# An audio tower with routed experts: a fifth early up product, the sigmoid moved into the early shared stage, and two weight copies behind early gates

**Trace summary.** How to read it: one execution, slowest core, us unless ns; L and a number is a source line. 1 busy time by engine, 2 the same in 40 slices (tenths; PEclk the granted TensorE clock), 3 DMA queues, 4 the chain that set the end, 5 groups by cost and what they waited for, 6 DMA issues and landing times.

```text
span 231.9 us, 6120 instructions
## 1 busy us (share of the span) xinstructions
PE 209.9 (90%) x1811; PEld 204.4 (88%) x1811; DVE 174.0 (75%) x800; ACT 110.5 (48%) x401; POOL 99.7 (43%) x124
## 2 busy tenths in 40 slices
PE   1989999999999999996997999999999999989820
PEld 1879999999999999984996999999999999989710
DVE  0476798989898988788846687777777777625995
ACT  2334564646465656456136555555555555532100
POOL 6000015444545454557600366666666666650000
PEclk9999999999999999999799999999999999999995
DMA  4499794010111111111313343333333321108845
GB/s 125 92 221 223 219 320 123 28 47 23 39 36 38 36 41 35 38 47 48 104 52 79 91 109 101 84 103 85 99 92 87 88 61 48 38 3 277 277 105 123
DMA packets 37216, 22.52 MB, mean 97 GB/s; under 512 B 16485, under 2 KB 35567, under 8 KB 37184
## 3 DMA queue, kind: packets, MB, share of 16 engines
q1 hardware_dynamic: 31712, 14.82, 24.7%
q0 software_dynamic: 3168, 6.13, 8.1%
q10 hardware_dynamic: 2304, 1.19, 1.9%
HBM read 13.88 MB, written 8.70 MB: 97 GB/s over the span
## 4 chain that ended last, share of the span: by engine, by line
PE 84%; DVE 9%; issue 2%; DMA 2%; ACT 1%; ACTq 1%; DVEq 0%
PE tok_ps L623 11%; PE tok_ps L486 10%; PE y_ps L623 10%; PE uT_ps L632 5%; PE n_ps L632 5%; PE y_ps L506 5%; PE V_ps L451 5%; PE V_ps L453 4%; PE V_ps L464 3%; DVE h_all L967 3%; PE V_ps L563 2%; PE xtok_ps L441 2%; PE V_ps L459 2%; PE y_ps L507 2%; PE xsT_ps L434 2%; DVE h_all L971 2%
## 5 line engine op out<-in xcount | busy, mean ns | idle before, releaser
L395 POOL DMA_INDIRECT routed<-send,slot_all x46 | 44.2, 961 | 66.5 <-ACT send L697 31.1
L400 POOL DMA_INDIRECT results<-yo,xg x53 | 52.0, 981 | 39.6 <-issue 24.0
L940 DVE COPY w_now<-w_all 128x768 f32 x53 | 39.0, 737 | 0.2 <-issue 0.2
L623 PE MATMUL tok_ps<-xgT,w_now 128*128 128x128 f32 x216 | 28.7, 276 | 0.8 <-DVE w_now L940 0.8
L651 ACT ACTIVATE XT<-V_ps 128x128 f32<-128x128 f32 x46 | 12.8, 277 | 32.3 <-PE V_ps L464 23.9
L623 PE MATMUL y_ps<-xgT,w_now 128*128 128x128 f32 x208 | 27.5, 275 | 0.0
L623 PEld LDWEIGHTS tok_ps<-xgT,w_now 128*128 128x128 f32 x216 | 26.3, 192 | 1.0 <-ACT xgT L651 1.0
L486 PE MATMUL tok_ps<-wT,xT 128*128 128x128 f32 x184 | 26.7, 289 | 0.0
L623 PEld LDWEIGHTS y_ps<-xgT,w_now 128*128 128x128 f32 x208 | 25.3, 192 | 0.0
L486 PEld LDWEIGHTS tok_ps<-wT,xT 128*128 128x128 f32 x184 | 23.3, 198 | 0.0
L862 DVE TENSOR_TENSOR hid<-act_h,tok_ps 128x256 f32<-128x256 f32 x30 | 12.6, 421 | 11.2 <-ACT act_h L731 9.8
(11 more groups left out here) (172 smaller groups left out, 512.0 us busy)
## 6 DMA issues: line engine op xcount, KB each, us to landing
xg<-routed SPq DMA_DIRECT2D x53, 66.0 KB, 1.9
xin<-in_x_dram SPq DMA_DIRECT2D x16, 128.0 KB, 3.0
w_all<-in_L_ffn_w_dram SPq DMA_DIRECT2D x2, 1024.0 KB, 8.0
xin<-results SPq DMA_DIRECT2D x5, 384.0 KB, 4.9
w_all<-in_L_ffn_w_dram SPq DMA_DIRECT2D x2, 512.0 KB, 10.4
xin<-results SPq DMA_DIRECT2D x2, 512.0 KB, 6.6
results<-yo,xg POOLq DMA_INDIRECT x53, 2.3
routed<-send,slot_all POOLq DMA_INDIRECT x46, 2.3
```

What stands on the lines that cost most here:

```text
L395: pool.indirect_dma_start(out=routed, out_offset=bass.IndirectOffsetOnAxis(ap=slot_all[:, k, j:j + 1], axis=0), in_=send[:, k, j, :], in_o ...
L400: pool.indirect_dma_start(out=results, out_offset=bass.IndirectOffsetOnAxis(ap=xg[:, k % XR, D:D + 1].bitcast(I32), axis=0), in_=yo[:, k % ...
L623: ins = pe.matmul(up_ps[t.index % 2][:, q * P:(q + 1) * P], w_now[:, t.index % 3, q * P:(q + 1) * P], xgT[:, t.index % 4, :], start=True, ...
L940: dve.tensor_copy(w_now[:, k % 3, :], w_all[:, bass.ds(expert(k, words), 1), :].rearrange("p a h -> p (a h)")).then_inc(S.w_placed, 1)
```

**Timings so far.**

| What | Value |
|---|---|
| Time, median of 3 runs (lowest to highest) | 234.58 us (233.6 to 235.38) |
| Time of the profiled execution | 233.68 us |
| Span of the profiled execution | 231.9 us |
| TensorE matmul busy | 209.9 us (90%) |
| VectorE busy | 174.0 us (75%) |
| ScalarE busy | 110.5 us (48%) |
| Mean granted TensorE clock | 0.979 |
| Read of a tile of routed rows (66 KB), issue to landing, median | 1.9 us |
| Last tower count to first expert up product, starts in the chain | 109.32 to 126.90 us |

**Reference program.**

```python
h = tok(x)                                      # patches @ W.T + b
h = h + attn(layernorm(h), ...)                 # a linear recurrence over steps, normalised per head
h = h + ffn(layernorm(h), ...)

def ffn(x, gate_w, biases, w1, w3, w2, sw1, sw3, sw2):   # DIM 128, HID 256, E 8, K 2
    xt = x.reshape(-1, 128)
    shared = silu(xt @ sw1) * (xt @ sw3) @ sw2
    scores = xt @ gate_w.T
    _, idx = top_k(scores + biases, 2)
    topv, _ = top_k(scores, 2)
    p = sigmoid(topv)
    p = p / sum(p, axis=-1, keepdims=True)
    h = silu(einsum('td,edh->eth', xt, w1)) * einsum('td,edh->eth', xt, w3)
    y = einsum('eth,ehd->etd', h, w2)
    comb = einsum('tk,tke->te', p, one_hot(idx, 8))
    return einsum('te,etd->td', comb, y) + shared
```

**Modification.** A fifth bank (`xsT_bank`) joins the four that the early up products use. The fifth up product is issued between the last logits (`drain_step(TILES + 6)`) and the last counts (`drain_step(TILES + 7)`), and each later one is issued one place earlier relative to the down products. `act_h` has four buffers in place of two. The sigmoid of the top scores comes before the eighth early SiLU on ScalarE, not after the twelfth. On VectorE the first two weight copies follow the last two early gates and their adds, not the end of the early stage; the packed expert words are loaded from the fifth early gate on, not from the seventh.

```diff
-        act_h = sb("act_h", [P, 2, 2 * P])
+        act_h = sb("act_h", [P, 4, 2 * P])
-        early_up_ps = (rows_bank, tok_ps, V_bank, xtok_ps)
+        early_up_ps = (rows_bank, tok_ps, V_bank, xtok_ps, xsT_bank)
...
             def early_up(k):
-                pe.wait_ge(S.shid_ready, max(k - 3, 0))
-                up(early_up_ps[k % 4], sw13, nT_all[:, k, :]).then_inc(S.sup_done, 1)
+                pe.wait_ge(S.shid_ready, max(k - 4, 0))
+                up(early_up_ps[k % 5], sw13, nT_all[:, k, :]).then_inc(S.sup_done, 1)
...
             drain_step(TILES + 6)
+            pe.wait_ge(S.xsT_copied, TILES)
+            early_up(4)
             drain_step(TILES + 7)
...
                 down(early_down_ps[k % 2], k)
-                if k + 4 < EARLY:
-                    early_up(k + 4)
-            for sm in (S.xsT_copied, S.scores_read, S.rank_read):
+                if k + 5 < EARLY:
+                    early_up(k + 5)
+            for sm in (S.scores_read, S.rank_read):
                 pe.wait_ge(sm, TILES)
...
             def shared_silu(k, ps_bank):
                 act.wait_ge(S.sup_done, k + 1)
-                act.wait_ge(S.shid_ready, max(k - 1, 0))
-                act.activation(act_h[:, k % 2, :], ps_bank[:, 0:2 * P], ACT.Silu).then_inc(S.sact_ready, 1)
+                act.wait_ge(S.shid_ready, max(k - 3, 0))
+                act.activation(act_h[:, k % 4, :], ps_bank[:, 0:2 * P], ACT.Silu).then_inc(S.sact_ready, 1)
 
             for k in range(EARLY):
-                shared_silu(k, early_up_ps[k % 4])
-            act.wait_ge(S.scores_read, TILES)
-            act.activation(sig[:, :, :], top_s[:, :, 0:2], ACT.Sigmoid).then_inc(S.sig_ready, 1)
+                if k == 7:
+                    act.wait_ge(S.scores_read, TILES)
+                    act.activation(sig[:, :, :], top_s[:, :, 0:2], ACT.Sigmoid).then_inc(S.sig_ready, 1)
+                shared_silu(k, early_up_ps[k % 5])
...
+            dve.wait_ge(S.ffn_loaded, 16 * 7)
             for k in range(4, EARLY):
                 early_gate(k)
                 early_add(k - 1)
-                if k >= 6 and len(words) < COLS // WORD:
+                if k < EARLY - 2 and len(words) < COLS // WORD:
                     words.append(load_word(dve, len(words)))
+                if k >= EARLY - 2:
+                    place_weights(k - EARLY + 2)
             early_add(EARLY - 1)
...
-            dve.wait_ge(S.ffn_loaded, 16 * 7)
-            place_weights(0)
-            place_weights(1)
```

More of the change, by code:

```diff
@@ L730, in step @@
                     wait_for(act, S.hid_ready, t.index - 1)
-                    act.activation(act_h[:, t.index % 2, :], up_ps[t.index % 2][:, 0:2 * P], ACT.Silu).then_inc(S.act_ready, 1)
+                    act.activation(act_h[:, t.index % 4, :], up_ps[t.index % 2][:, 0:2 * P], ACT.Silu).then_inc(S.act_ready, 1)
                 if t := tile(0, s, -2, NT, XR):
@@ L858, in _, with gate_hidden @@
             unrolled_steps(step, 3, TILES + 6)
-            def gate_hidden(turn, ps_bank, done):
-                dve.tensor_tensor(hid[:, turn, :, :].rearrange("p q n -> p (q n)"), act_h[:, turn, :],
+            def gate_hidden(k, ps_bank, done):
+                dve.tensor_tensor(hid[:, k % 2, :, :].rearrange("p q n -> p (q n)"), act_h[:, k % 4, :],
                                   ps_bank[:, 2 * P:4 * P], ALU.mult).then_inc(done, 1)
@@ L867, in shared_gate @@
                 dve.wait_ge(S.sout_done, max(k - 1, 0))
-                gate_hidden(k % 2, ps_bank, S.shid_ready)
+                gate_hidden(k, ps_bank, S.shid_ready)
             def early_gate(k):
-                shared_gate(k, early_up_ps[k % 4])
+                shared_gate(k, early_up_ps[k % 5])
             def shared_add(k, ps_part):
@@ L929, in _ @@
             words = []
-            for k in range(4, EARLY):
-                early_gate(k)
-                early_add(k - 1)
-                if k >= 6 and len(words) < COLS // WORD:
-                    words.append(load_word(dve, len(words)))
-            early_add(EARLY - 1)
             def place_weights(k):
@@ L942, in _ @@
             dve.wait_ge(S.ffn_loaded, 16 * 7)
-            place_weights(0)
-            place_weights(1)
+            for k in range(4, EARLY):
+                early_gate(k)
+                early_add(k - 1)
+                if k < EARLY - 2 and len(words) < COLS // WORD:
+                    words.append(load_word(dve, len(words)))
+                if k >= EARLY - 2:
+                    place_weights(k - EARLY + 2)
+            early_add(EARLY - 1)
             for k in range(NT):
@@ L947, in _ @@
                 wait_for(dve, S.out_done, k - 1)
-                gate_hidden(k % 2, up_ps[k % 2], S.hid_ready)
+                gate_hidden(k, up_ps[k % 2], S.hid_ready)
                 if k + 2 < NT:
```

**Predicted.** The prediction took the waits from the last counts to the first expert up product to run almost wholly on TensorE; 0.89 + 1.1 = about 2.0 us saved gave 232.6 us, range 231.4 to 234.3.

**Outcome.** The edit saved 0.69% of the run time.

The changed kernel takes 232.69 us (median of 17 runs, 232.56 to 233.7) against 234.72 us (17 runs, 233.33 to 235.61) for the kernel before: ratio 0.9931, 95% interval 0.9913 to 0.9949. The profiled execution has a span of 230.8 us where that of before has 231.9 us.

What follows compares the result with a forecast made beforehand.

Steps and rivals of the forecast that it cites:

- The sum of 2.0 us: Last counts to first expert up product: 0.89 us of work plus 1.1 us of clock leave, passed on by the TensorE-bound stage.
- The clock's term: TensorE after the idle stretch: first down and up products lose 1.56 us at clock 0.50; perhaps 1.1 us returns.
- So 0.89 us leaves the path: TensorE's fifth up product moves ahead of the last counts into a longer wait for VectorE's picks, saving its 0.89 us.
- counted as 0.0: At the tail, one weight copy moves off the wait but delays the last gate by about as much: 0.0.
- rightly counted as nothing: On ScalarE, the sigmoid's table load of 1.28 us falls where there is slack.
- the way to 236.3 us: Clock still falls and both table loads around the sigmoid, 2.56 us, reach the path through late gates; slower by over 1%: 0.05.

**Why the prediction was right, and which terms were not.**

The forecast was 232.6 us, within 1% and faster; measured were 232.69 us against 234.72 us, 2.03 us or 0.9% less. The sum of 2.0 us was right, its terms were not: three of them were mis-sized, and they made up for one another, so the nearness of the number is in part luck.

**The main cause is TensorE's granted clock, 1.45 of the 2.03 us.** A product of the same size put into the gap of the kernel before, written to a bank that nobody reads, took that kernel from 234.72 to 233.27 us although it only adds work (ratio 0.9952, interval 0.9926 to 0.9979). In its trace the granted clock from 110 to 113 us is 1.00, that is 2.4 GHz; in the profiled execution of the kernel before it was 0.50, 1.2 GHz, after 2.5 us in which TensorE had been busy for 0.83 us. The Trainium skill, page "TensorE: Matmul & The Clock Gate", section "What's actually happening", says that the clock has these two levels and that activity is what releases the low one; the traces here agree, with 0.50 behind the idle stretch and 1.00 behind the filled one.

**The clock's term was mis-sized: 1.1 us forecast, 1.45 us measured, and that it came so near is luck.** The forecast took 1.56 us as lost in one execution, with a mean clock of 0.979 and the clock back by about 113 us, and had most of it return. In an execution of that kind much less returns: with the spare product the second down starts at 112.40 in place of 112.64 us, since it then waits 0.84 us for VectorE's gate, and from the last counts to the first expert up product 0.36 us are gained. Against the 9 of 28 executions of the kernel before with a mean clock of 0.973 or more (median 233.82 us), the spare product gave 0.55 us. The median gain is larger because the 19 others had 0.971 or less and took 234.64 us and more, a kind whose trace the forecast had not seen. The times before could have warned of it: the median was 234.58 us and the profiled execution 233.68 us. A trace of an execution at 0.971, of a kernel with only the sigmoid and the weight copies moved, shows 0.50 still from 113 to 116 us; it took 235.36 us. The Trainium skill says in the same section of the page "TensorE: Matmul & The Clock Gate" that the chip's look at the activity runs freely and does not start with the kernel, so that the same work meets it at different phases; this fits the two traces, but no run here shows the phase itself.

**"So 0.89 us leaves the path" is the step that failed: 0.23 us was measured.** The forecast counted the whole length of the fifth up product, because it moves ahead of the last counts. With the product and the fifth bank, but without the other two parts, the kernel took 233.04 us, against 233.27 us with the spare product. The product does run earlier: the ninth down starts 0.95 us sooner than with the spare one. But the last downs then wait for VectorE's gates, and the twelfth starts only 0.27 us sooner. The loads of expert words between the gates account for a part of what is held back: taken two at a time to earlier gates in the whole change, they gave 0.30 us more (232.39 against 232.69 us). What the rest of the tail would give is open; in that trace the twelfth gate still stands behind the first weight copy of 0.56 us.

Nor does the product save time by standing ahead of the counts. With a spare product in the gap and the real one behind the counts, the kernel took 232.59 us, no more than the 232.69 us of the whole change: TensorE waits there for the second gate, behind VectorE's counting chain, and the wait has room for a product (0.84 us of idle time after the whole change, 0.51 us with the product behind the counts). The second down starts 3.00 us behind the last counts in the one trace and 3.01 us in the other. That leaves the fifth bank, which lets the later products be issued a place earlier, as the source of what was saved; this is argued and not shown, for no run has that bank by itself.

**The weight copies were counted as 0.0 and gave, with the word loads that moved ahead of them, about 0.4 us.** With both put back the kernel took 233.09 us. The forecast said that a copy would delay the last gate by as much as it saves. The twelfth down does start no earlier, 124.60 us with the copies moved and 124.59 us with them put back, yet not later either: without the copy ahead of it VectorE loads an expert word at that place. The first expert up product no longer waits 0.77 us for the copy, but 0.26 us for the turned rows. No run moves the copies without the loads.

**The sigmoid was rightly counted as nothing.** With the copies put back, the kernel took 233.09 us with the early sigmoid and 233.04 us with the late one. Its two table loads of 1.28 us hold the eighth SiLU until 117.18 us, and the down that needs its gate starts at 120.82 us; the way to 236.3 us, with both loads on the path, did not come about.

The steps below half a microsecond rest on medians and on traces that agree with them; the interval of each kernel against the one before is about 0.6 us to either side. They are shown less firmly than the clock. With the sigmoid and the weight copies moved alone the kernel took 234.12 us, 0.6 us below the kernel before. At a like clock it is 0.2 us below (0.971 or less: 234.55 against 234.76 us) or 0.4 us (0.973 or more: 233.41 against 233.82 us), which the copies can explain. The rest is the share of low clocks: half of its 12 executions had 0.971 or less, where it was 19 of 28 of the kernel before, and 11 of 20 in a second set. That this share differs by more than chance is not shown.

**What to carry to other kernels.**

Before work is moved into a gap of TensorE, look at the granted clock behind the gap in several executions, and try a spare product in the gap first: here it told with two added lines that 1.45 of 2.03 us were the clock's. Work taken off a chain counts only as far as the next engine's chain allows: follow the chain to the end of the stage with the work taken out, here to the gates of the last three downs. A trace shows one execution: where the median of the times lies away from it, the terms read from it are not those of the median. Look at the stage's end for small work that stands between the gates: six loads of a word, taken ahead of the tail, gave 0.30 us.

**What the runs showed that was not expected.**

More work made the kernel faster: 0.89 us of discarded matmuls in an idle stretch brought 1.45 us. The longest idle time ahead of the fall in the kernel before was only 1.18 us at a stretch, between a score and the last counts:

```profile
107.76 0.39 PE L493 MATMUL n_ps<-gateT,nT_all 128*128 128x8 f32 x2
109.32 0.18 PE L476 MATMUL uT_ps<-oh,tri 128*128 128x8 bf16 x1 [1.18 <-DVE oh L779]
```

And the length of the fall differs between executions of one kernel: in one trace the granted clock was back at 1.00 in the window from 113 to 116 us, in another with the same gap it was 0.50 there. A filled gap does not rule it out: 1 of 12 executions with the spare product had a mean clock of 0.970 and took 235.51 us, and 5 of the 17 of the changed kernel had 0.974 and took 233.13 to 233.7 us.
